# Fastmax attention with a gated FFN: output banks of their own in PSUM, scores one pair ahead, and a new order of each pair's work

### Which function is being tuned?

```python
xn = layernorm(X)
q, k, v = (heads(xn @ W.T) for W in (Wq, Wk, Wv))     # b, 16, 512, 64
q = q / max_n(norm(q))                                # largest norm over tokens, per head
k = k / max_n(norm(k))
kv = cumsum(k[..., :, None] * v[..., None, :], axis=2)
num = cumsum(v, axis=2) + einsum('bhnd,bhnde->bhne', q, kv)
den = arange(1, n + 1) + einsum('bhnd,bhnd->bhn', q, cumsum(k, axis=2))
s = (num / den).merge_heads() @ Wo.T + bo
h = silu(xn @ wg.T) * (xn @ wu.T)                     # wg, wu, wd dequantised by 1/127
g = silu(h @ wd.T)
out = X + s * g
```

### What does the change do?

The outputs get two banks of their own (b_o), which takes the banks b_t and b_x: the state moves to the end of the first of them, values and FFN products go to the two score banks, and the sums and the turned output to b_n or b_y. The scores of pair u+1 are made in the turn of pair u. TensorE's order in a pair becomes values, output projection, q and k projections, FFN product; then norms, states, scores of u+1, sums and state product; then spread_norms, own product 0, a sum product where there is one, and own product 1. The other engines are put in a matching order: on VectorE split_k moves to the start of the next pair, and on ScalarE the copies of sums, values and outputs stand ahead of the squares. The FFN products move one pair later. The diff, cut to its core:

```diff
-        b_t = pb("b_t")
-        b_x = pb("b_x")
+        b_o_both = ctx.enter_context(nc.psum_tensor("b_o", [P, 2, 512], F32))
         b_y = pb("b_y")
 
         def o_bank(h):
-            return b_s_both[:, h, 0:C * VE].rearrange("p (c e) -> p c e", c=C)
+            return b_o_both[:, h, 0:C * VE].rearrange("p (c e) -> p c e", c=C)
 
         def q_bank(n):
-            return b_s_both[:, 0] if n == 1 else b_q[:, :]
+            return b_o_both[:, 0] if n == 1 else b_q[:, :]
 
         def k_bank(n):
-            return b_s_both[:, 1] if n == 1 else b_k[:, :]
-
-        first_banks = (b_x[:, :], b_y[:, :], b_x[:, :], b_y[:, :])
+            return b_o_both[:, 1] if n == 1 else b_k[:, :]
+
+        b_v = b_s_both[:, 0]
+        b_f = b_s_both[:, 1]
+        first_banks = (b_s_both[:, 0], b_s_both[:, 1], b_s_both[:, 0], b_s_both[:, 1])
+
+        def sums_bank(b):
+            return b_n if b else b_y
+
         norms_ps_view = b_n[:, 0:N // 2]
         spread_ps = b_n[:, 256:260]
         norm_max_ps = b_n[:, 262:263]
-        st_ps = b_t[:, 0:3 * VE].rearrange("p (c e) -> p c e", c=3)
+        st_ps = b_o_both[:, 0, 512 - 3 * VE:512].rearrange("p (c e) -> p c e", c=3)
...
+                    split_weights(u, 0)
                     if t in (3, 5, 7):
-                        hidden_lo(b, (t - 3) // 2)
+                        hidden_lo(b, t // 2 - 1)
                     if not (first and t == 0):
                         outputs_lo(u - 1)
-                    split_weights(u, 0)
-                    if u + 2 < PAIRS:
-                        invert_norms(u + 2)
-                        split_weights(u, 1)
                     if t == 0 and not last:
                         ln_rstd_of(b + 1)
                     if t == 0 and not first:
                         scale_gate(b - 1)
+                    split_weights(u, 1)
+                    if u + 2 < PAIRS:
+                        invert_norms(u + 2)
                     if t == 1 and not last:
                         rows_lo(b + 1)
...
             def scores(u):
                 pe.wait_ge(q_lo_ready, u + 1 if some(u) else 2)
                 pe.wait_ge(k_lo_ready, u + 1 if some(u) else 2)
-                if some(u):
-                    pe.wait_ge(o_ready, u)
                 for c in range(C):
                     cols = slice(c * P, (c + 1) * P)
                     for p, (k_part, q_part) in enumerate(((k_hi, q_hi), (k_hi, q_lo), (k_lo, q_hi))):
...
                                 mm.then_inc(scores_ps, 1)
 
             def sums_before(u):
-                pe.wait_ge(weights_ready, 2 * u + 2)
+                pe.wait_ge(state_lo_ready, u + 1)
                 for c in range(1, C):
                     for h in range(2):
                         rows = slice(h * DH, (h + 1) * DH)
...
                                   start=(c == 1), stop=False, skip_group_check=True)
 
             def attend_before(u):
-                pe.wait_ge(state_hi_ready, u + 1)
-                pe.wait_ge(state_lo_ready, u + 1)
                 for c in range(1, C):
...
-                    if more:
-                        project_qk(n)
-                    if first and t == 0:
-                        pe.wait_ge(v_lo_ready, C)
-                    scores(u)
-                    if t in (1, 3, 5):
-                        pe.wait_ge(silu_h_ready, NF * b + (t + 1) // 2)
-                    if t in (2, 4, 6):
-                        pe.wait_ge(hidden_ready, NF * b + t // 2)
-                    if t == 0 and not first:
-                        pe.wait_ge(gate_ready, b)
-                    if more:
-                        norms(n)
-                    if t == 3 and not first:
-                        pe.wait_ge(out_ready, b)
-                    if t == 4 and not last:
-                        pe.wait_ge(xc_lo_ready, b + 2)
-                    if t in (0, 1) and first:
-                        pe.wait_ge(vs_lo_ready, t + 1)
-                    if t in (5, 7) and not last:
-                        pe.wait_ge(vs_lo_ready, 2 * b + (t + 1) // 2)
-                    states(u, half, pair, NP * b + (4 if t < 4 else 8))
-
-                    if t < 5 or not last:
-                        pe.wait_ge(v_lo_ready, NP * b + 4 + t)
+                    pe.wait_ge(weights_ready, 2 * u + 1)
                     if first and t == 0:
                         v_weights(2)
                     if t < 4:
-                        values(b, 1, t, b_x[:, :])
+                        values(b, 1, t, b_v)
                     elif not last:
                         if t == 4:
                             x_turned(b + 1)
-                        values(b + 1, 0, t - 4, b_x[:, :])
-
-                    if more:
-                        spread_norms(n)
+                        values(b + 1, 0, t - 4, b_v)
+
                     if first and t == 2:
                         pe.wait_ge(wo_hi_ready, 1)
                         pe.wait_ge(wo_lo_ready, 1)
                     if not (first and t < 2):
                         project_out(u - 2)
 
+                    if more:
+                        project_qk(n)
+                    if first and t == 0:
+                        scale_of_columns()
+                        pe.wait_ge(col_step, 1)
+                        sum_values(0, 1)
+
+                    pe.wait_ge(weights_ready, 2 * u + 2)
+                    if first and t == 1:
+                        ffn_weights(3)
+                    if t in (1, 3, 5):
+                        ffn_gate(b, t // 2)
+                    if t in (2, 4, 6):
+                        ffn_up(b, t // 2 - 1)
+                    if t == 7:
+                        ffn_down(b)
+
+                    if t == 3 and not first:
+                        pe.wait_ge(out_ready, b)
+                    if t == 4 and not last:
+                        pe.wait_ge(xc_lo_ready, b + 2)
+                    if t in (5, 7) and not last:
+                        pe.wait_ge(vs_lo_ready, 2 * b + (t + 1) // 2)
+                    if more:
+                        norms(n)
+                    if some(u):
+                        pe.wait_ge(o_ready, u)
+                    states(u, half, pair, NP * b + (4 if t < 4 else 8))
+
+                    if u + 1 < PAIRS:
+                        if t < 4 or not last:
+                            pe.wait_ge(v_lo_ready, NP * b + 5 + t)
+                        if t in (1, 3, 5):
+                            pe.wait_ge(silu_h_ready, NF * b + (t + 1) // 2)
+                        if t in (2, 4, 6):
+                            pe.wait_ge(hidden_ready, NF * b + t // 2)
+                        if t == 7:
+                            pe.wait_ge(gate_ready, b + 1)
+                        scores(u + 1)
+
+                    if t == 0 and first:
+                        pe.wait_ge(vs_lo_ready, 2)
                     sums_before(u)
                     attend_before(u)
-                    if t == 0 and first:
-                        sum_values(0, 1)
+                    if more:
+                        spread_norms(n)
+                    attend_own(u, 0, half, pair)
+                    if more:
+                        pe.wait_ge(norm_sq_ready, n + 1)
                     if t == 2 and not first:
                         turn_mixed(b - 1)
                     if t == 3 and not last:
                         sum_xn(b + 1)
                     if t in (4, 6) and not last:
                         sum_values(b + 1, t // 2 - 2)
-
-                    attend_own(u, 0, half, pair)
-                    if first and t == 0:
-                        scale_of_columns()
-                    if more:
-                        pe.wait_ge(norm_sq_ready, n + 1)
-                    if first and t == 0:
-                        ffn_weights(3)
-                    if t in (0, 2, 4):
-                        ffn_gate(b, t // 2)
-                    if t in (1, 3, 5):
-                        ffn_up(b, t // 2)
-                    if t == 7:
-                        ffn_down(b)
                     attend_own(u, 1, half, pair)
...
             def copy_weights(u, h):
                 act.wait_ge(weights_ready, 2 * u + h + 1)
                 if some(u):
-                    act.wait_ge(o_ps, 2 * u)
+                    act.wait_ge(o_ps, 2 * u - 1 + h)
                 act.activation(w_hi[:, h], weights[:, h], ACT.Copy).then_inc(w_hi_ready[h], 1)
...
             def body(b, first, last):
                 for t in range(NP):
                     u = b * NP + t
                     n = u + 2
                     more = n < PAIRS
+                    if t == 4 and not last:
+                        copy_xc(b + 1)
+                    if t in (5, 7) and not last:
+                        copy_sums(b + 1, t // 2 - 2)
+                    if t < 4:
+                        copy_values(1, t, NP * b + 5 + t, 16 * b, b_v)
+                    elif not last:
```

(147 more changed lines are left out.)

7 lines of the change are left out of this document (3 added, 4 removed).

### What did one profiled run look like?

How to read it: one execution, slowest core, us unless ns; L and a number is a source line. 1 busy time by engine, 2 the same in 40 slices (tenths; PEclk the granted TensorE clock), 3 DMA queues, 4 the chain that set the end, 5 groups by cost and what they waited for, 6 DMA issues and landing times.

```text
span 1002.4 us, 38487 instructions
## 1 busy us (share of the span) xinstructions
PE 948.9 (95%) x15063; PEld 569.7 (57%) x15063; DVE 832.0 (83%) x1951; ACT 736.5 (73%) x1348; POOL 638.1 (64%) x666
## 2 busy tenths in 40 slices
PE   4889999999999999999999999999999999999996
PEld 1456555655565555556655555555555555655553
DVE  6788888888888888888888888888888888888785
ACT  5577777777877777777867777777777777777772
POOL 6476666666665665766666666665756666666563
PEclk9799999999999999999999999999999999999999
DMA  4143453545435353443635335353353535344342
GB/s 139 31 79 65 72 100 61 106 61 88 86 68 102 63 105 65 74 97 65 106 62 103 69 69 101 63 103 65 76 95 68 102 63 105 67 72 90 61 87 47
DMA packets 288820, 80.20 MB, mean 80 GB/s; under 512 B 262016, under 2 KB 288256, under 8 KB 288640
## 3 DMA queue, kind: packets, MB, share of 16 engines
q1 hardware_dynamic: 288640, 77.73, 41.0%
HBM read 11.08 MB, written 4.19 MB: 15 GB/s over the span
## 4 chain that ended last, share of the span: by engine, by line
POOL 54%; issue 34%; PE 6%; DVE 3%; ACT 1%; POOLq 1%; DMA 0%; ACTq 0%; DVEq 0%
POOL w_lo L452 26%; POOL o_lo L458 12%; POOL norm_inv L445 6%; POOL hid_lo L463 6%; POOL ln_rstd L439 2%; POOL gate_up L478 2%; POOL xs_lo L471 1%; PE b_s L665 1%; PE b_n L632 1%; PE b_t L648 1%; PE b_s L693 1%; ACT w_hi L942 1%; POOLq L451 0%; ACT q_hi L922 0%; DMA x_in<-X 0%
## 5 line engine op out<-in xcount | busy, mean ns | idle before, releaser
L458 POOL TENSOR_TENSOR o_lo<-o,o_hi 128x512 f16<-128x512 f32 x127 | 147.5, 1161 | 286.2 <-ACT o_hi L955 286.2
L452 POOL TENSOR_TENSOR w_lo<-weights,w_hi 128x512 f16<-128x512 f32 x254 | 294.2, 1158 | 14.6 <-ACT w_hi L942 7.5
L1154 DVE SCALAR_TENSOR_TENSOR weights<-b_s,causal 128x512 f32<-128x512 f32 x256 | 176.5, 690 | 51.8 <-PE b_s L665 51.5
L942 ACT ACTIVATE w_hi<-weights 128x512 f16<-128x512 f32 x256 | 162.6, 635 | 52.5 <-DVE weights L1154 52.5
L910 ACT ACTIVATE q_sq<-b_q 128x512 f32<-128x512 f32 x127 | 75.8, 597 | 113.4 <-PE b_q L581 113.4
L693 PE MATMUL b_s<-v_hi,w_hi 128*128 128x66 f16 x1024 | 120.4, 194 | 10.4 <-POOL w_lo L452 4.3
L693 PEld LDWEIGHTS b_s<-v_hi,w_hi 128*128 128x128 f16 x1024 | 93.1, 97 | 56.4 <-POOL w_lo L452 36.7
L693 PE MATMUL b_s<-v_lo,w_hi 128*128 128x66 f16 x1024 | 119.3, 193 | 0.0
L693 PE MATMUL b_s<-v_hi,w_lo 128*128 128x66 f16 x1024 | 118.4, 193 | 0.0
L1199 DVE SCALAR_TENSOR_TENSOR k_lo<-b_k,norm_inv,k_hi 128x512 f16<-128x512 f32 x127 | 94.7, 746 | 12.2 <-ACT k_hi L929 1.4
L648 PEld LDWEIGHTS b_t<-v_hi,k_tok 128*64 128x64 f16 x1536 | 72.5, 109 | 52.1 <-issue 51.9
(11 more groups left out here) (250 smaller groups left out, 2888.5 us busy)
## 6 DMA issues: line engine op xcount, KB each, us to landing
x_in<-X SPq DMA_DIRECT2D x16, 256.0 KB, 3.8
x_res<-X SPq DMA_DIRECT2D x16, 256.0 KB, 3.2
out<-out_sb SPq DMA_DIRECT2D x16, 256.0 KB, 2.8
k_tok<-k_hi SPq DMA_TRANSPOSE x128, 2.3
k_tok<-k_lo SPq DMA_TRANSPOSE x128, 2.4
oT_hi<-o_hi SPq DMA_TRANSPOSE x127, 2.5
oT_lo<-o_lo SPq DMA_TRANSPOSE x127, 2.5
wv<-WvT SPq DMA_DIRECT2D x1, 512.0 KB, 3.9
```

Of the source, the lines that this page charges most:

```text
L452: pool.tensor_tensor(w_lo[:, h], weights[:, h], w_hi[:, h], ALU.subtract).then_inc(w_lo_ready[h], 1)
L458: pool.tensor_tensor(o_lo[:, u % 2], o[:, u % 2], o_hi[:, u % 2], ALU.subtract)\
L942: act.activation(w_hi[:, h], weights[:, h], ACT.Copy).then_inc(w_hi_ready[h], 1)
L1154: dve.scalar_tensor_tensor(out=weights[:, h], in0=b_s_both[:, h].rearrange("p (c q) -> p c q", c=C), scalar=W_SCALE, in1=causal_all, op0=A ...
```

### How fast was the old version?

| what | value |
| --- | --- |
| time, median of 3 (lowest, highest) | 1004.73 us (1004.49, 1004.74) |
| profiled execution: time, span | 1004.08 us, 1002.4 us |
| PE busy | 948.9 us (95%) |
| DVE busy | 832.0 us (83%) |
| ACT busy | 736.5 us (73%) |
| POOL busy | 638.1 us (64%) |
| chain that ended last | POOL 54%, issue 34%, PE 6%, DVE 3% |
| mean granted TensorE clock | 0.992 |
| one reading of o on ACT (o_hi), mean | 0.622 us |
| one w_lo on POOL, mean | 1.158 us |

### What did the forecast say?

The prediction took the ring from one pair's norms to the next as the bound: 8 x 7.3 + 2.3 = 60.7 us a batch, +16 us over 16 batches, a third of it taken: 1010 us, 8 in 10 within 980 to 1032.

### What happened to the run time?

The edit cost 9.9% of the run time.

The changed kernel took 1103.5 us (median of 4, 1103.3 to 1104.0) against 1004.6 us for the kernel before (median of 4): 1.099 times as long, with a 95% interval of 1.097 to 1.101. The profiled execution spans 1101.9 us.

What follows compares the result with a forecast made beforehand.

Steps and rivals of the forecast that it cites:

- The waits for w_lo go: On TensorE, scores leave the ring of scores, weights, w_hi, w_lo and own product, so waits of 0.2 to 0.3 us go.
- Two of six turns between tile shapes go, 0.2 us a pair: On TensorE, scores, sums and state product share one tile shape, saving 0.2 us a pair; TensorE alone needs about 6.9 us.
- The ring from one pair's norms to the next is 7.3 us: Norms through state product, spread_norms, norm_inv, then k_hi, v_hi, o_hi and two squares on ScalarE, plus hand-overs: 7.3 us.
- The sum, 8 x 7.3 + 2.3 = 60.7 us a batch: Eight norms rings plus 2.3 us for extra work lying on them: 60.7 us a batch, 1.0 more than before.
- Taking a third of the 16 us: Over 16 batches the ring adds 16 us; some extras should hide, so a third is taken, giving about 1010 us.
- The strongest way to the other side, 973 us: Early k_hi brings the norms ring under 7.0 us; saved turns and w_lo waits give 0.25 us a pair over 128 pairs.

### Why was the prediction wrong?

The forecast was 1010 us, within 980 to 1032, with slower as the likelier side. The kernel took 1103.5 us. The side was right, though at 0.50 against 0.42 the forecast hardly leaned to it, and the size was off by more than a factor of ten.

**The main cause.** The change leaves TensorE's work as it was and lets it stand still more, waiting for what the other engines and the transposes hand over: 12.9 us of gaps in a batch instead of 7.3, in 16 batches. 3.8 us of these stand ahead of the output projection, which waits for transposed outputs. It had stood in the middle of the pair after next, over 12 us behind the own products; moved to the start it is wanted 8.5 us behind them. The others that grew are hand-overs with VectorE and ScalarE: 1.0 us more ahead of the norms, 1.0 ahead of the sums, 0.95 ahead of the k projection. The long wait for the transposes costs a second time: seven times the granted clock fell to 1.2 GHz at it, about 11 us in all, where in the kernel before it did not fall between start-up and tail.

What stands behind these waits is my reading, and no run tested it by itself (none put TensorE's old order back and kept the new banks). Values and output projection come first and everything small comes in one run, so after the own products TensorE has only some 2 us of work that needs nothing new. In that time VectorE must normalise (0.20 and 0.69 us), make k_lo (0.74) and make the weights of head 1 (0.68), one after another, and the outputs must pass ScalarE, GpSimd and a queue of transposes of 1.2 us each.

**What shows it.** With the output projection alone put back, all waits for transposes went and the kernel still took 1099.7 us, since the k projection then waited for k_lo, 4.8 us a batch. With that and a second w_hi buffer it took 1093.8 us. With k_lo and the squares ahead of the outputs on top it took 1117.1 us, and the FFN product waited for the weights of head 1, 4.5 us a batch; with the weights ahead too, 1081.9 us, and the sums waited for state_lo, 4.1 us a batch. None of these reorderings came near the kernel before: most of what one wait lost another gained. Taking work out of the two queues did help: with k_lo and both squares cut to a quarter of their columns, the kernel with late projection and second buffer took 1024.8 us instead of 1093.8, with every matmul in place. How much the kernel before would gain from a shorter k_lo was not tried; from the shorter squares alone it gained 17 us. So how much of the 69 us belongs to the change stays open.

**Point by point.**

- *The waits for w_lo go.* Right. They were 4.3 us on PE and 36.7 us on its weight loads before, and they no longer stand among the waits.
- *Two of six turns between tile shapes go, 0.2 us a pair.* Half right. Scores, sums and state product share a shape, and two turns went. But spread_norms, moved between the state product and the own products, now takes 0.10 us more: its two halves start 0.13 us apart, 0.03 before (what follows starts 0.11 us behind the second half in both kernels). So about 0.1 us a pair was saved, and the sums then waited for state_lo: they start 0.21 us later behind the scores than streaming needs.
- *The ring from one pair's norms to the next is 7.3 us.* The count was near: at t=5 to 6 of one batch norms start at 482.83 and 490.40, 7.6 us apart. Its path was wrong in one step. The forecast had it run k_hi, v_hi, o_hi, squares on ScalarE alone. The trace has k_hi, then k_lo on VectorE behind the normalising, then the k projection, then k_sq. And the ring was taken as the only one; shortening both squares, which lie on it, took 9 us off (up to 18 at an equal clock) where 40 to 50 were expected if it alone set the pace.
- *The sum, 8 x 7.3 + 2.3 = 60.7 us a batch.* This is the step that failed. It took one ring as the pace and put every other hand-over at nothing, and a batch took 66.4 us. It had no term for k_lo behind the normalising in VectorE's queue: 0.95 us a batch ahead of the k projection, and 4.8 us once the output projection ahead of it was put back. And it had none for the transposed outputs, though the diff moves the output projection from behind the run to the start of the pair. SyncE issues four transposes a pair and six at t=2, at 1.2 us each and in order; the wait there was 2.85 us, and all gaps ahead of that projection make 3.8 us a batch, 61 us in 16 batches. With the transposes of the next batch's rows issued behind those of the outputs the kernel took 1078.0 us, 25 us less, of which 8 to 11 are clock.
- *Taking a third of the 16 us.* The reason given, that some of the extras should hide, has nothing in the profile behind it. It took 11 us off the forecast, little beside the 99 us that the kernel grew.
- *The strongest way to the other side, 973 us.* It needed a norms ring under 7.0 us. No run of the changed kernel came near that: even with the output projection put back, short squares and a short k_lo a batch took 61.0 us, 7.6 a pair.

The transposes stand in one queue in this kernel. On splitting them the Trainium skill, DMA: Bandwidth & Descriptors, section "Latency and other measured facts", states that two DMA transposes in flight on different queues silently corrupt both outputs and have to be serialised; no run here tried it. It would rule out transposes running in two queues at once as the way to the early projection. That the FFN product had to wait for VectorE's reading of head 1's scores follows from their sharing a bank: the data would be overwritten. The Trainium skill, PSUM — Partial Sum Buffer, section "PSUM bank collisions raise a hardware error", states that the chip does not hold one engine back for another in a bank but raises an error, and that semaphores have to guard by bank (or bank and group of 32 partitions), not by address. The traces show the guarded wait (0.42 us at 476.84 us, in the kernel that took 1117.1 us); none shows an unguarded access.

### What carries over to other kernels?

When a product moves within a software pipeline, count for each of its inputs the time from when it is made to when it is wanted, DMA queues included, and not only what the engines are busy with. Work that needs nothing new is worth most right behind the step that starts the other engines' chains; grouping small matmuls to save turns of 0.1 us can take that cover away. And where easing one wait moves the time by little, look in the new trace for the wait that came in its place before calling the first one harmless. When two kernels differ by a per cent, compare their granted clocks too: here a batch in which the clock fell at a wait of 2.8 us took about 1.5 us more than one in which it did not.

### What was not expected of the hardware?

Between groups of matmuls that use the array in different tile shapes TensorE's starts lie 0.09 to 0.12 us further apart than the streaming needs, with no wait in the profile: 0.12 us from norms to states, 0.10 from states to scores, 0.09 from the state product to spread_norms. The same was seen behind spread_norms, a product of 4 columns in fp32 (0.11 us in both kernels), and between its two halves when it follows the state product (0.13 us, against 0.03 when it follows a value projection). A transpose by DMA held SyncE's queue for 1.2 us and sometimes more (2.23 us for oT_hi behind the two transposes of the rows), so with four to six of them a pair the order in the queue decides when the outputs arrive; with the outputs' ahead of the rows' the kernel took 25 us less. And TensorE's clock fell at single waits in a kernel that is otherwise busy 9 tenths of the time: at waits of 2.1 to 2.9 us ahead of the output projection the granted clock fell to 1.2 GHz seven times, while behind eight waits of 1.4 to 2.85 us at the same place it stayed at 2.4 GHz.
